# Grouped attention in a four-layer kernel: four PSUM banks for maxima and side products, three single banks for scores, and a new order of the work

## The edit

The parts become two fp32r values in place of three bf16 ones, and a product holds three terms over 48 rows in place of six over 96 (50 in place of 99 rows where the maxima are added). Queries and keys are stacked twice, at partition 0 and at partition 64, and two heads' products are issued one behind the other on the two row halves. PSUM is dealt out anew: four banks in place of three for maxima and side products, three single banks in place of two double ones for the scores; the exponential is taken for each bank, 32 of 512 elements in a group in place of 16 of 1024. The maxima run three key tiles further ahead, so that the maxima are turned behind key tile 5 of the group before, and all side products are spread over the tiles. The reciprocal of the sums is taken on 128x16 numbers and then spread over the rows by TensorE; the projection adds straight into the activations. The keys are split on VectorE in place of GpSimd. The diff, cut to its core (the same order is followed on VectorE, and the DMA queue stacks the double copies):

```diff
-TERMS = [(0, 0), (0, 1), (1, 0), (1, 1), (0, 2), (2, 0)]
+TERMS = [(0, 0), (0, 1), (1, 0)]
 TERM_ROWS = HD2 * len(TERMS)
+ROWS = 64
 GV = ["bq", "bk", "bo", "gamma", "beta"]
...
-    k_part, q_part = sb("k_part", [P, 3, S], BF16), sb("q_part", [P, 3, T], BF16)
-    k_st = sb("k_st", [TERM_ROWS + 3, KV2, S], BF16)
-    q_st = sb("q_st", [TERM_ROWS + 3, 2, 2 * G2, T], BF16)
+    raw_q = ExitStack()
+    qf = raw_q.enter_context(nc.sbuf_tensor("gq_qf", [P, T], F32))
+    raw_q.close()
+    q_lo = sb("q_lo", [P, T], F32R)
+    q_hi = sb("q_hi", [P, T], F32R)
+    k_part = sb("k_part", [P, 2, T], F32R)
+    k_st = sb("k_st", [ROWS + TERM_ROWS + 2, KV2, S], F32R)
+    q_st = sb("q_st", [ROWS + TERM_ROWS + 2, 2, 2, G2 // 2, T], F32R)
...
-    RING = 3
+    m_part = sb("m_part", [G2 * QT, 2, P], F32R)
+
+    RING = 4
+    SCORES = 3
     dve_bank = [ps(f"dve_bank{i}", [P, T]) for i in range(RING)]
-    score = [ps(f"score{i}", [P, 2, T]) for i in range(2)]
+    score = [ps(f"score{i}", [P, T]) for i in range(SCORES)]
...
+    EARLY = 5
+    AHEAD = 3
+    TURN_AT = KT - AHEAD
...
+    def extras(g, kt, first=False, last=False):
+
+        names = {2: ["sums"], 4: ["spread"]}.get(kt, []) if g > 0 or not first else []
+        if kt == TURN_AT and not (last and g == KV2 - 1):
+            names = names + ["turn"]
+        if kt == KT - 1 and next_pair(0, g, last):
+            names = names + ["queries"]
+        if g == 0:
+            names = names + {0: ["values0"], 1: ["values1"]}.get(kt, [])
+        if g == 5 and not last:
+            names = names + {1: ["keys0"], 2: ["keys1"]}.get(kt, [])
+        if g in (4, 6, 7) or g == 1 and not first:
+            names = names + {0: ["out0"], 1: ["out1"], 3: ["out2"], 6: ["out3"]}.get(kt, [])
+        if g == 2 and not first:
+            names = names + {1: ["mean"], 6: ["var"]}.get(kt, [])
+        return names
+
+    def made_pair(b, g):
+
+        return {4: (b, 1), 6: (b, 3), 7: (b, 5), 1: (b - 1, 7)}[g]
+
+    def score_slots(kt, unit):
+
+        at = 4 * kt + 2 * unit
+        return (0, 1) if at == 0 else (at % SCORES, (at + 1) % SCORES)
+
+    def maxima_of(b, g, kt, last):
+
+        step, at = (1, kt + AHEAD) if kt < TURN_AT else (2, kt - TURN_AT)
+        if last and g + step >= KV2:
+            return None, ()
+        return group(b, g + step), range(4 * at, 4 * at + 4)
+
...
-        def maximum(b, g, i, base):
-
-            qt, h, half = i // (2 * G2), i // 2 % G2, i % 2
+        def maxima(b, g, i, base):
+
+            qt, unit, half = i // (2 * G2), i // G2 % 2, i // 2 % 2
             if i == 0:
-                pe.wait_ge(q_stacked, (b * FT + g // 2 + 1) * 16 * len(TERMS))
+                pe.wait_ge(q_stacked, (b * FT + g // 2 + 1) * 16 * STACKS)
                 if g == 0:
-                    pe.wait_ge(k_stacked, (b + 1) * 16 * len(TERMS))
+                    pe.wait_ge(k_stacked, (b + 1) * 16 * STACKS)
                 if g == EARLY:
-                    pe.wait_ge(k_last, (b + 1) * 16 * len(TERMS))
-            nc.tensor.matmul(take(base)[:], q_st[0:TERM_ROWS, g // 2 % 2, g % 2 * G2 + h, qt * P:(qt + 1) * P],
-                             k_st[0:TERM_ROWS, g, half * T:(half + 1) * T], start=True, stop=True).then_inc(dve_full, 1)
+                    pe.wait_ge(k_last, (b + 1) * 16 * STACKS)
+            for j, bank in enumerate(take_two(base)):
+                rows = slice(j * ROWS, j * ROWS + TERM_ROWS)
+                nc.tensor.matmul(bank[:], q_st[rows, g // 2 % 2, g % 2, unit, qt * P:(qt + 1) * P],
+                                 k_st[rows, g, half * T:(half + 1) * T], start=True, stop=True).then_inc(dve_full, 1)
...
             if kt == 0 and unit == 0:
-                pe.wait_ge(m_stacked, (n + 1) * 48)
+                pe.wait_ge(m_stacked, (n + 1) * 64)
             if masked and g == 0 and unit == 0:
                 pe.wait_ge(maskT_in[kt // (KT // 2)], b * 16 + 16)
-            pe.wait_ge(score_free, n * UNITS + 2 * kt + unit + 1)
+            pe.wait_ge(score_free, 2 * n * UNITS + 4 * kt + 2 * unit + (3 if kt + unit == 0 else 2))
+            slots = score_slots(kt, unit)
             for j in range(2):
-                h = g % 2 * G2 + 2 * unit + j
-                mm = nc.tensor.matmul(score[unit][:, j, :], k_st[:, g, kt * P:(kt + 1) * P], q_st[:, g // 2 % 2, h, :],
-                                      start=True, stop=not masked)
-                if masked:
-                    mm = nc.tensor.matmul(score[unit][:, j, :], ident[:], maskT[:, kt, :], start=False, stop=True)
+                rows = slice(j * ROWS, j * ROWS + TERM_ROWS + 2)
+                mm = nc.tensor.matmul(score[slots[j]][:], k_st[rows, g, kt * P:(kt + 1) * P],
+                                      q_st[rows, g // 2 % 2, g % 2, unit, :], start=True, stop=not masked)
+            if masked:
+                for j in range(2):
+                    mm = nc.tensor.matmul(score[slots[j]][:], ident[:], maskT[:, kt, :], start=False, stop=True)
             mm.then_inc(score_full, 1)
 
         def weigh(b, g, kt):
@@ -2125,99 +2170,125 @@
             n = b * KV2 + g
             if kt == 0:
                 wait(pe, raw_done, n)
-                if g == 0:
-                    pe.wait_ge(v_done, b + 1)
-            pe.wait_ge(score_free, n * UNITS + 2 * kt + 2 + 2)
+            if g == 0 and kt % (KT // 2) == 0:
+                pe.wait_ge(v_done, 2 * b + kt // (KT // 2) + 1)
+            pe.wait_ge(score_free, 2 * n * UNITS + 4 * kt + 4 + SCORES)
             for h in range(G2):
                 mm = nc.tensor.matmul(out_bank[32 * h:32 * h + 32, :], v_st[:, kt, g, :],
                                       probs[(2 * kt + h // 2) % 4][:, h % 2, :], start=kt == 0, stop=kt == KT - 1,
                                       skip_group_check=True)
             mm.then_inc(pv_done, 1)
...
-        def normalize(b, g, base):
+        def weight_sums(b, g, base):
 
             pe.wait_ge(raw_done, b * KV2 + g + 1)
-            nc.tensor.matmul(take(base)[:], weight_sum[:], raw[g % 2][:], start=True, stop=True).then_inc(dve_full, 1)
-
-        def project(b, g, base):
-
-            pe.wait_ge(att_done, b * KV2 + g + 1)
-            for mt in range(FT):
-                bank = take(base)
-                for i in (g - 1, g):
-                    mm = nc.tensor.matmul(bank[:], Wo[:, i, mt * P:(mt + 1) * P], att[i % 4][:], start=i == g - 1, stop=i == g)
-                mm.then_inc(dve_full, 1)
+            bank = take(base)
+            for qt in range(QT):
+                mm = nc.tensor.matmul(bank[:, qt * G2:(qt + 1) * G2], raw[g % 2][:, qt * P:(qt + 1) * P],
+                                      weight_sum[:, 0:P:32],
+                                      start=True, stop=True, skip_group_check=True)
+            mm.then_inc(dve_full, 1)
+
+        def spread(b, g, base):
+
+            pe.wait_ge(inv_done, b * KV2 + g + 1)
+            bank = take(base)
+            for qt in range(QT):
+                for h in range(G2):
+                    mm = nc.tensor.matmul(bank[32 * h:32 * h + 32, qt * P:(qt + 1) * P],
+                                          inv[:, qt, h:h + 1].broadcast_to([P, 32]), ident[:], start=True, stop=True,
+                                          skip_group_check=True)
+            mm.then_inc(dve_full, 1)
+
+        def project(b, g, mt, base):
+
+            if mt == 0:
+                pe.wait_ge(att_done, b * KV2 + g + 1)
+            bank = take(base)
+            for i in (g - 1, g):
+                mm = nc.tensor.matmul(bank[:], Wo[:, i, mt * P:(mt + 1) * P], att[i % 4][:], start=i == g - 1, stop=i == g)
+            mm.then_inc(dve_full, 1)
...
+        def main(b, g, base, masked, first=False, last=False):
             for kt in range(KT):
-                for unit in range(2):
-                    scores(b, g, kt, unit, masked)
-                    for i in maxima_of(kt)[unit:unit + 1] if nx else ():
-                        maximum(*nx, i, base)
-                if kt == 1 and g == 0:
-                    values(b, base)
+                nx, items = maxima_of(b, g, kt, last)
+                scores(b, g, kt, 0, masked)
+                if items:
+                    maxima(*nx, items[0], base)
+                scores(b, g, kt, 1, masked)
                 if kt > 0:
                     weigh(b, g, kt - 1)
                 elif g > 0 or not first:
                     weigh(*before(b, g), KT - 1)
-                for i in maxima_of(kt)[2:] if nx else ():
-                    maximum(*nx, i, base)
-                if kt == 2 and g == KV2 - 2 and not last:
-                    keys(b + 1, base)
-                if g == 3 and not first:
-                    if kt == 2:
-                        layer_mean(b - 1, base)
-                    if kt == 4:
-                        layer_var(b - 1, base)
-
-            if nx:
-                turn(*nx, base)
-            if g > 0 or not first:
-                normalize(*before(b, g), base)
```

(128 more changed lines are left out.)

234 lines of the change are left out of this document (123 added, 111 removed).

## The program it belongs to

```python
# B = 4, l = 512 query tokens, s = 1024 context tokens; NH = 32 heads of HD = 16, KVH = 8 key heads, GROUPS = 4
q = hidden_state @ Wq + bq
k = encoder_hidden_state @ Wk + bk
v = encoder_hidden_state @ Wv + bv
q = q.reshape(b, l, KVH, GROUPS, HD).transpose(0, 2, 3, 1, 4)
k = k.reshape(b, s, KVH, HD).transpose(0, 2, 1, 3)
v = v.reshape(b, s, KVH, HD).transpose(0, 2, 1, 3)
scale = 1.0 / jnp.sqrt(jnp.asarray(HD, q.dtype))
scores = jnp.einsum('bkgld,bksd->bkgls', q, k) * scale
scores = scores + encoder_attention_mask[:, :, None, :, :]
attn = jax.nn.softmax(scores, axis=-1)
out = jnp.einsum('bkgls,bksd->bkgld', attn, v)
out = out.transpose(0, 3, 1, 2, 4).reshape(b, l, H)
out = out @ Wo + bo
x = out + hidden_state
mu = jnp.mean(x, axis=-1, keepdims=True)
var = jnp.var(x, axis=-1, keepdims=True)
return (x - mu) * jax.lax.rsqrt(var + EPS) * gamma + beta
```

## Baseline

| | us |
|---|---|
| median of 3 runs (lowest to highest) | 4982.95 (4974.56 to 4983.11) |
| the profiled execution's own time | 4981.72 |
| span of the profiled execution | 4980.1 |
| busy in the span: TensorE (PE) | 4023.7 (81%) |
| VectorE (DVE) | 3444.6 (69%) |
| ScalarE (ACT) | 1499.0 (30%) |
| GpSimd (POOL) | 1803.2 (36%) |

### Profiler output for the unedited kernel

One profiled execution on the slowest core, in us unless ns is written; L12 is line 12 of the kernel. 1 busy time (PEld: TensorE's weight loads), 2 busy tenths in 40 slices (PEclk: granted clock), 3 DMA queues, 4 the chain that ended last, 5 costly groups with the idle time before them and its releaser, 6 DMA issues. The chain is left out here.

```text
span 4980.1 us, 51607 instructions
## 1 busy us (share of the span) xinstructions
PE 4023.7 (81%) x15328; PEld 1748.4 (35%) x15394; DVE 3444.6 (69%) x4282; ACT 1499.0 (30%) x2156; POOL 1803.2 (36%) x1195
## 2 busy tenths in 40 slices
PE   6898999699977777775858998988986776877668
PEld 2333333177832222221542232322322222222236
DVE  5766666443248888887547877787884788788954
ACT  1323332321112222222313444444452222222222
POOL 1656655410034545553530100101000554545544
PEclk8999999899989999997888999999998999999879
DMA  3111111100020000001031121302101000000000
GB/s 124 49 38 60 33 49 43 74 1 0 1 79 20 15 15 23 15 15 51 34 124 24 37 64 38 73 13 68 39 11 69 23 15 15 15 23 15 15 35 26
DMA packets 77113, 184.33 MB, mean 37 GB/s; under 512 B 13488, under 2 KB 47024, under 8 KB 70576
## 3 DMA queue, kind: packets, MB, share of 16 engines
q1 hardware_dynamic: 72816, 156.00, 10.6%
q0 software_dynamic: 4032, 25.17, 1.4%
HBM read 140.76 MB, written 39.85 MB: 36 GB/s over the span
## 5 line engine op out<-in xcount | busy, mean ns | idle before, releaser
L2299 DVE TENSOR_REDUCE gq_mx<-gq_dve_bank 128x1 f32<-128x512 f32 x1024 | 640.4, 684 | 159.0 <-PE gq_dve_bank L2099 152.1
L2454 ACT ACTIVATE gq_probs<-gq_score 128x1024 f32<-128x1024 f32 x512 | 497.1, 1021 | 550.3 <-PE gq_score L2117 540.6
L1530 POOL TENSOR_TENSOR at_total<-at_total,at_probs 128x1024 f32<-128x1024 f32 x192 | 449.7, 2376 | 69.3 <-ACT at_probs L1490 69.3
L663 POOL TENSOR_TENSOR L3tm_states<-L3tm_states,L3tm_r 128x512 f32<-128x512 f32 x256 | 332.6, 1302 | 323.9 <-DVE L3tm_states L397 323.0
L663 POOL TENSOR_TENSOR L1tm_states<-L1tm_states,L1tm_r 128x512 f32<-128x512 f32 x256 | 332.5, 1302 | 323.9 <-DVE L1tm_states L397 322.9
L1490 ACT ACTIVATE at_probs<-at_score 128x1024 f32<-128x1024 f32 x256 | 250.9, 1022 | 591.3 <-PE at_score L1202 541.2
L2099 PE MATMUL gq_dve_bank<-gq_k_st,gq_q_st 96*128 96x512 bf16 x1024 | 367.3, 398 | 51.2 <-DMA gq_q_st<-q_parts 25.8
L1371 DVE TENSOR_REDUCE at_mx<-at_dve_bank 128x1 f32<-128x512 f32 x512 | 316.7, 683 | 47.2 <-PE at_dve_bank L1185 45.3
L2117 PE MATMUL gq_score<-gq_q_st,gq_k_st 99*128 99x512 bf16 x1024 | 314.8, 390 | 34.1 <-DMA gq_q_st<-gq_m_part 18.3
L397 DVE TENSOR_TENSOR_SCAN L1tm_states<-L1tm_w,L1tm_states,L1tm_kv_bank 128x512 f32<-128x512 f32 x256 | 325.2, 1271 | 4.0 <-ACT L1tm_w L568 3.9
L397 DVE TENSOR_TENSOR_SCAN L3tm_states<-L3tm_w,L3tm_states,L3tm_kv_bank 128x512 f32<-128x512 f32 x256 | 325.1, 1270 | 4.0 <-ACT L3tm_w L568 3.9
(11 more groups left out here) (410 smaller groups left out, 7979.9 us busy)
## 6 DMA issues: line engine op xcount, KB each, us to landing
at_k_st<-k_parts SPq DMA_DIRECT2D x48, 256.0 KB, 4.5
gq_q_st<-q_parts SPq DMA_DIRECT2D x96, 128.0 KB, 4.8
at_ctxT<-context SPq DMA_DIRECT2D x4, 2048.0 KB, 7.4
k_parts<-at_k_part SPq DMA_DIRECT2D x16, 512.0 KB, 2.6
L1tm_v_st<-v_parts SPq DMA_DIRECT2D x16, 512.0 KB, 3.4
L1cm_mask_b<-L_mask SPq DMA_DIRECT2D x4, 2048.0 KB, 7.2
gq_ctxT<-context POOLq DMA_DIRECT2D x4, 2048.0 KB, 11.2
gq_mask<-L_mask POOLq DMA_DIRECT2D x16, 512.0 KB, 8.9
```

The lines of the kernel that those rows point to most:

```text
L663: nc.gpsimd.tensor_tensor(at, at, r[:, ft % 2], ALU.mult).then_inc(rs_done, 1)
L1530: nc.gpsimd.tensor_tensor(heads, probs[unit][:] if kt == 1 else heads, probs[i % 4][:], ALU.add)\
L2299: nc.vector.tensor_reduce(mx[:, h, qt, half:half + 1], full(base)[:], AX_X, ALU.max).then_inc(dve_free, 1)
L2454: nc.scalar.activation(probs[i % 4][:], score[unit][:], ACT.Exp).then_inc(score_free, 1)
```

## Forecast, written ahead of the run

VectorE was taken as the bound, 27 us a group, plus 2.5 for TensorE and three banks: 29.5 against 34.4. Over 32 groups 157 us, plus 15 for start and tail, gave 4983 - 172 = 4811 us, range 4745 to 4895.

## Measured

| | us |
|---|---|
| before, median of 4 runs (lowest to highest) | 4981.56 (4974.56 to 4983.11) |
| after, median of 4 runs (lowest to highest) | 5058.88 (5047.25 to 5069.68) |
| after, the profiled execution's own time and span | 5069.68, 5068.0 |

The account below looks back on a forecast made before the run.

Parts of the forecast that it names:

- The boundary between groups vanishes: Between groups: running the maxima three tiles ahead hides the chain of turning, DMA, queries and reciprocal; ScalarE idled 7.41 us there.
- The reciprocal falls from 3.34 to an estimated 0.2 us: In the chain at the group boundary: the 3.34 us reciprocal is cut to an estimated 0.2 us.
- VectorE's work falls by 3.1 us a group: VectorE in each group: fewer splits save 3.1 us of 27.1; with no last big add, about 23.6 us remain.
- A shorter start and tail give 15 us: Outside the 32 groups: a shorter start and tail save some 15 us on top of 157 us.
- ScalarE takes 0.60 us for each bank and is no bound by itself: Exponentials in each group: 32 x 0.60 + 0.6 = 19.8 us on ScalarE, no bound by itself.
- The floor is VectorE's 27 us a group, and TensorE with its three banks adds 2.5 us: Each group: VectorE's floor of 27 us plus 2.5 us for TensorE's side products and waits on exponentials, 29.5 us.
- The strongest way to slower: Exponential pairs wait 0.9 us for scores, 33.6 us a group, plus 3 us side products: 5053 us; slower given chance 0.05.

## Looking back

### Why the prediction was wrong

It forecast 4811 us (4745 to 4895), faster with a chance of 0.93. Measured were 5058.88 us, 77 us slower than before and 248 us above the forecast. The main cause: with three single banks for the scores, TensorE can't make a key tile's second pair of scores before ScalarE has ended the first exponential. That makes one serial loop of both engines, about 2.8 us for a bare tile and bound by nobody's busy time, and every side product that TensorE has to do inside a tile is added to it in full. Put alone into the kernel before, this deal of the banks made it 168 us slower (5148.89 against 4981.36 us), at nearly the same clock. Taken back alone in the changed kernel (four score banks, three for the rest), the time fell from 5058.88 to 4928.84 us. By the estimates below, some 45 of the 248 us are the clock's and some 200 the loop's, which ate the whole forecast gain.

Point by point:

- The boundary between groups vanishes. Right. A group without projection, keys or values took 29.2 us before, 8 key tiles of 2.84 and some 6.5 us of boundary. After, the maxima are turned inside a tile for 0.64 us, and the next group's scores follow without that gap.
- The reciprocal falls from 3.34 to an estimated 0.2 us. Right, 0.25 us.
- VectorE's work falls by 3.1 us a group, from 27.1 to 24.0. Right: from the first scores to the last exponentials it fell from 878.60 to 767.92 us, 3.5 us for each of 32 groups. The 1100.5 us from which a group's share was read hold the maxima of only 31 groups (990 of 1024 reductions), so that the 34.4 and 27.1 us a group are some 3% low; no step hangs on that.
- A shorter start and tail give 15 us. This was an estimate with no rows behind it, and no such gain shows: what lies outside the stretch from the first scores to the last exponentials took 3850.2 us in the profiled execution before and 3859.0 after.
- ScalarE takes 0.60 us for each bank and is no bound by itself. Right in the duration (594 ns), wrong in what was concluded from it. Its busy share is not the question; one exponential lies between the first and the second pair of scores. With each exponential shortened by 0.21 us (half of its columns left out) every tile became 0.21 us shorter and the kernel 61 us faster, though ScalarE is busy for half of the time. Cutting the exponentials in two without changing the banks cost the kernel before only 3 us.
- The floor is VectorE's 27 us a group, and TensorE with its three banks adds 2.5 us. This is the step that failed: the 2.5 us for TensorE and the three banks. TensorE's side products were set beside VectorE's work as if they ran at the same time, and the wait was a guess with no rows behind it. At the full clock, key tiles take 2.80 us bare, 3.44 with the turning, 4.1 with the sums, 4.1 with the spreading, 5.0 with a projection piece and 6.8 with the queries. For an average group that is 22.4 us of tiles, 0.6 + 1.3 + 1.3 for turning, sums and spreading, 4.4 for two of four projection pieces (four pieces in every second group), 2.0 for queries and 2.0 for keys and values, 34 us. With the half-clock stretches, the layer norm and the waits for stacked rows it was 37.8 us (1209.0 over 32) where 29.5 was forecast. With one of the two fp32 products of each projection piece left out, such a tile fell from 5.04 to 4.17 us, the 0.86 us that the product takes.
- In the kernel before, the queries were free and nearly half of the projection was, since they stood on TensorE in the very gap in which the maxima went through VectorE and DMA: a group took 29.2 us with the queries and 29.1 without, and the projection, eight fp32 products of 0.86 us or 6.9 us, made it 33.0. The change closed the gap and so took away their cover. The gap was no idle time of TensorE; it was where its side products were done.
- The strongest way to slower was put as each pair of exponentials waiting 0.9 us for its scores, 36.6 us a group and 5053 us. The total is close to the measured 5058.88, and the mechanism named was the right one, but its terms were not: a bare unit takes 1.4 us and not 2.1, and side products take some 12 us a group and not 3. It deserved far more than a chance of 0.05.

The clock is a second cause. Over the layer's stretch the mean granted clock was 0.97 before and 0.90 after, 77 and 232 us at half clock (1.2 GHz in place of 2.4). Windows of the changed kernel, two key tiles with the same projection piece in two batches, and two bare tiles, the first of each two at the full clock (columns: window, its length, busy time of PE, PEld, DVE, ACT, POOL, granted clock, DMA share, GB/s):

```profile
2988.65:2993.69 5.04, 4.51 (x22) 1.51 (x21) 3.15 (x6) 2.17 (x4) 0.00 (x0) 1.00 0.00 0
3305.60:3313.26 7.66, 7.31 (x21) 2.30 (x20) 3.11 (x6) 2.17 (x4) 0.00 (x0) 0.56 0.00 0
3332.61:3335.41 2.80, 2.26 (x17) 0.75 (x16) 2.04 (x3) 2.07 (x4) 1.56 (x2) 1.00 0.00 0
3346.65:3350.97 4.32, 3.98 (x17) 1.15 (x16) 2.11 (x5) 2.17 (x4) 0.00 (x0) 0.50 0.00 0
```

And two bare tiles of the kernel before:

```profile
3152.61:3155.45 2.84, 2.84 (x17) 0.86 (x16) 2.05 (x4) 1.94 (x2) 1.50 (x2) 1.00 0.01 2
2883.43:2888.80 5.37, 5.37 (x17) 1.22 (x18) 1.57 (x3) 2.65 (x3) 0.00 (x0) 0.50 0.00 0
```

After, a bare tile takes 4.32 us at half clock and 2.80 at full, so about 35% of a half-clock stretch is lost; before it was 5.37 against 2.84, 47%. That makes some 81 us lost after (0.35 x 232) and 36 before (0.47 x 77), so some 45 of the 79 us by which the stretch grew are the clock's, an estimate. The other 34 or so are left at the full clock: there too the change is slower, but by little, since the loop took back what the shorter boundary and the shorter reciprocal had gained. The Trainium skill ("TensorE: Matmul & The Clock Gate", HAM oscillation) counts half of the throttled time as lost; by that, an estimate, the 155 us more would be 78 us. The tiles before come near it, those after show less; there TensorE is busy 3.98 of 4.32 us, while before it is busy all of the 5.37, and the exponentials in the loop take 0.54 us each at half clock too. The measurement decides.

What sends the clock down is not settled. The runs show that it follows the layout of the work and not its amount. With four score banks in the changed kernel half-clock time was 78 us, and with its side products moved into TensorE's wait, no work less, 107. With 55 us of projection work taken out it was 325 us, and the kernel gained only 17 us, in one run. Three score banks do not do it by themselves: in the kernel before they left it at 97 us. So the clock's part can't be added to the part of the banks as if the two were independent: the one run that undid the deal gave back both, 130 us.

Four score banks did not give the forecast time either. At 4928.84 us (ratio 0.9891 to before) the group still takes 33.2 us (1063.8 over 32). A tile with a projection piece is 4.28 to 4.46 us long behind a tile with a side product and 4.95 behind a plain one, where it was 5.0 with three, so the side products on TensorE are still paid for in the main, and TensorE now waits 96.7 us for banks that VectorE frees. Whether they could be covered whole was not tried.

### What to carry to other kernels

Count a loop's stages through every engine before trusting busy times: with buffers for one and a half units, each hand-over and each instruction between two hand-overs is on the path, whatever the engines' shares. Before closing a gap, look at what stands in it on the in-order engine; work that was free there has to be paid elsewhere, and if it must be spread over a loop, put it where that engine waits (93 us here for the order alone, by the estimate above some 44 of them through the clock) and give the loop's own buffers the spare bank first. The Trainium skill ("TensorEngine Tiling (Array Packing)", Gotcha 1: PSUM Pressure) says that different row tiles write to different banks; here each pair of row-half products takes two banks at once, and of the seven banks the scores did better with four (4928.84 us) than with three (5058.88).

### What the runs showed of the hardware

- Two fp32r products on the two row halves (48 rows each, 512 columns) go through almost together: in the changed kernel a score pair starts at 3137.61 and the maxima pair behind it at 3137.88, 0.27 us for a pair, where two bf16 products over 99 rows took 0.43 us (2932.26 to 2932.69 in the kernel before with the new banks, scores then maxima). This gain of the change was real; with three banks it turned into waiting.
- Less work on TensorE raised its half-clock time: with one of the two products of each projection piece left out of the changed kernel, 55 us of work, it went from 232 to 325 us over the layer, and some two thirds of what the tiles had gained was lost again (17 us of 55, in one run).
- A bare key tile at half clock took 4.32 us against 2.80 in the changed kernel and 5.37 against 2.84 in the kernel before; TensorE was busy 3.98 us of the first and all of the second.
